# The one-hots of the neighbour table made plain on VectorE and weighted on ScalarE, with the record scatters tied more loosely

## The edit

VectorE makes one plain lane one-hot for 8 columns in a single instruction of 128x1024 (`bare_hot`, three buffers), where it made 16 weighted ones of 128x128. ScalarE makes the 16 weighted ones from it, with the value as the scale of its activation, one group ahead of its part of the projections; its projection code is otherwise what it was, cut in the same pieces as TensorE's. The ring of the one-hots has 4 buffers for 5. `RANK_LAG` goes from 14 to 24. All semaphores of the sort but two are cleared by SyncE in the middle of the edge stage and released after it.

```diff
@@ -52,11 +52,12 @@
 REC = 2 + 2 * EDGE_DIM
 EPS = 1e-5
 TC = 8
-TBUF = 5
+TBUF = 4
+BARE = 3
 PIECES = 3 + CH
 PLEAD = 3
 APARTS = 8
-RANK_LAG, PLACE_LAG = 14, 10
+RANK_LAG, PLACE_LAG = 24, 10
 HALF = 64
 ABOVE = 65536.0
 
@@ -258,6 +259,7 @@
             off_i = o.sb("off_i", [2 * HALF, EC], I32)
             off_b = o.sb("off_b", [2 * HALF, EC], BF16)
         lane_hot = [m.sb(f"lane_hot{b}", [P, TC, 2, P], F16) for b in range(TBUF)]
+        bare_hot = [m.sb(f"bare_hot{b}", [P, TC, P], F16) for b in range(BARE)]
         col_hot = [m.sb(f"col_hot{b}", [P, TC, NCOL], F16) for b in range(TBUF)]
         w_u = m.sb("w_u", [P, KD, HID])
         u_out = [m.sb(f"u_out{b}", [P, CH * P]) for b in range(2)]
@@ -289,6 +291,7 @@
         s_high, s_low = m.sem("s_high"), m.sem("s_low")
         s_first = m.sem("s_first")
         s_order, s_scat = m.sem("s_order"), m.sem("s_scat")
+        s_bare, s_weighed = m.sem("s_bare"), m.sem("s_weighed")
         s_hot, s_hot_used, s_table = m.sem("s_hot"), m.sem("s_hot_used"), m.sem("s_table")
         s_w, s_u2b, s_x = m.sem("s_w"), m.sem("s_u2b"), [m.sem(f"s_x{b}") for b in range(2)]
         s_ln = m.sem("s_ln")
@@ -425,32 +428,54 @@
                                attr[:, :].rearrange("p (c w) -> p c w", w=EDGE_DIM)[:, part, :],
                                ACT.Copy).then_inc(s_high, 1)
 
...
+            def weigh(g):
+                act.wait_ge(s_bare, g + 1)
+                if g >= TBUF:
+                    act.wait_ge(s_hot_used, g - TBUF + 1)
+                for j in range(TC):
+                    for k in range(2):
+                        last = act.activation(lane_hot[g % TBUF][:, j, k, :], bare_hot[g % BARE][:, j, :], ACT.Copy,
+                                              scale=val[:, k, TC * g + j:TC * g + j + 1])
+                last.then_inc(s_weighed, 1)
+
+            def transposed(c, n):
+                if c > 0 and n == 0:
                     act.wait_ge(s_pq, node_product(c, 0, 0))
...
+                a, b = TURNS[n]
+                act.wait_ge(s_tr, 3 * c + n + 1)
+                act.activation(xtc[:, :, a * P:b * P].rearrange("p k (t n) -> p k t n", n=P),
+                               tr[:, 0:(b - a) * KD * P].rearrange("p (t k n) -> p k t n", k=KD, n=P),
+                               ACT.Copy).then_inc(s_xt, 1)
+
+            def projected(c, t):
+                n = CH * c + t
...
+            weigh(0)
+            for g in range(EC // TC):
+                if g + 1 < EC // TC:
+                    weigh(g + 1)
+                if 0 <= g - PLEAD < PIECES * NCH:
+                    c, at = divmod(g - PLEAD, PIECES)
+                    if at < len(TURNS):
+                        transposed(c, at)
+                    else:
+                        projected(c, at - len(TURNS))
 
         def sort_vector(dve):
             step = Chain(dve, s_dve)
@@ -616,6 +641,7 @@
             step.link(dve.tensor_copy(col[:, :, 0], hi_i[:, :]))
             dve.wait_ge(s_low, APARTS)
 
+            lane_iota = p_iota[:, 0:P].rearrange("p (a n) -> p a n", a=1)
             cols_iota = p_iota[:, 0:NCOL].rearrange("p (a n) -> p a n", a=1)
 
             def normalize(c):
@@ -639,19 +665,20 @@
                                   col[:, TC * g:TC * g + TC, :].to_broadcast([P, TC, NCOL]),
                                   ALU.is_equal).then_inc(s_dve, 1)
                 step.n += 1
-                for j in range(TC):
-                    c = TC * g + j
-                    for k in range(2):
-                        last = dve.scalar_tensor_tensor(
-                            out=lane_hot[b][:, j, k, :], in0=p_iota[:, 0:P], scalar=lane[:, c:c + 1],
-                            in1=val[:, k, c:c + 1].to_broadcast([P, P]), op0=ALU.is_equal, op1=ALU.mult)
-                last.then_inc(s_hot, 1)
+                col_done = step.n
+                if g >= BARE:
+                    dve.wait_ge(s_weighed, g - BARE + 1)
+                dve.tensor_tensor(bare_hot[g % BARE][:, :, :], lane_iota.to_broadcast([P, TC, P]),
+                                  lane[:, TC * g:TC * g + TC].rearrange("p (c a) -> p c a", a=1).to_broadcast([P, TC, P]),
+                                  ALU.is_equal).then_inc(s_bare, 1)
+                dve.wait_ge(s_dve, col_done)
+                dve.sem_inc(s_hot, 1)
 
             for g in range(EC // TC):
                 if g % PIECES == 0 and g // PIECES < NCH:
                     normalize(g // PIECES)
                 hot(g)
-            dve.wait_ge(s_hot, EC // TC)
+            dve.wait_ge(s_bare, EC // TC)
             step.link(dve.tensor_scalar(own_row[:, :], C.part_f[:, :], float(EARLY_NODES // P), float(-NPAD // 2), ALU.mult, ALU.add))
             dve.wait_ge(s_table, 2)
             step.link(dve.tensor_scalar(C.dloc[:, :], acc[1][:, 0:NCOL], 0.0, own_row[:, 0:1], ALU.is_equal, ALU.mult))
@@ -693,6 +720,7 @@
             def place(g):
                 b = g % TBUF
                 pe.wait_ge(s_hot, g + 1)
+                pe.wait_ge(s_weighed, g + 1)
                 for j in range(TC):
                     for k in range(2):
                         last = pe.matmul(acc[k][:, 0:NCOL], lane_hot[b][:, j, k, :], col_hot[b][:, j, :], start=False,
@@ -760,6 +788,7 @@
             edge_of_table(False)
 
         sort = Names()
+        sort.done_sems = [sem for sem in m.sems if sem not in (s_first, s_scat)]
         sort.sync, sort.gpsimd, sort.scalar = sort_sync, sort_gpsimd, sort_scalar
         sort.vector, sort.tensor = sort_vector, sort_tensor
         return sort
@@ -837,6 +866,9 @@
                     if at == 0 and n - 1 + RB < NBLOCK:
                         sp.wait_ge(s_add, BT * n)
                         records(n - 1 + RB)
+                    if g == NGS // 2:
+                        for sem in sort.done_sems:
+                            sp.sem_clear(sem)
                 for b in range(AB):
                     sp.wait_ge(s_flush[b], 16 * (NGS // AB))
 
@@ -991,6 +1023,8 @@
                     if g > 0:
                         sums(g - 1)
                 sums(NGS - 1)
+        for sem in sort.done_sems:
+            nc.release_semaphore(sem)
 
 
 def load_own_buckets(nc, eng, ap, most):
```

More of the change, by code:

```diff
@@ L426, in sort_scalar @@
                                ACT.Copy).then_inc(s_high, 1)
-            for c in range(NCH):
-                if c > 0:
-                    act.wait_ge(s_pq, node_product(c, 0, 0))
[L431 to L453, removed]
@@ new lines, in projected @@
+            def projected(c, t):
+                n = CH * c + t
+                act.wait_ge(s_pq, node_product(c, t, 0) + 1)
+                if n >= 2:
+                    act.wait_ge(s_pst[n % 2], 32 * (n // 2))
+                act.activation(p_out[n % 2][:, :], pq[node_product(c, t, 0) % 4][:, :], ACT.Copy).then_inc(s_taken, 1)
+                act.wait_ge(s_pq, node_product(c, t, 1) + 1)
+                if n >= 2:
+                    act.wait_ge(s_qst[n % 2], 16 * (n // 2))
+                act.activation(q_out[n % 2][:, :], pq[node_product(c, t, 1) % 4][:, :], ACT.Copy).then_inc(s_taken, 1)
+                for e in range(U_BEFORE[t], U_BEFORE[t + 1]):
+                    k, (a, b) = e // 2, HALVES[e % 2]
+                    done = KH // 2 * c + k // 2
+                    act.wait_ge(s_pq, update_product(c, e) + 1)
+                    if done > 0:
+                        act.wait_ge(s_ust[k % 2], 16 * done)
+                    act.activation(u_out[k % 2][:, a * P:b * P], pq[update_product(c, e) % 4][:, 0:(b - a) * P], ACT.Identity,
+                                   bias=b_u[:, k:k + 1]).then_inc(s_taken, 1)
```

## The program it belongs to

```python
x = x + gnn(layernorm(x), edge_index, edge_attr_16)          # L0, one message layer over 53125 edges
x = x + moe_ffn(layernorm(x))                                # L0
x = x + sage_sage(layernorm(x), edge_index)                  # L1, two neighbour averages
x = x + top_k_ffn(layernorm(x))                              # L1

# L0 gnn: i = edge_index[0] (src), j = edge_index[1] (dst)
h = relu(concatenate([nodes[i], nodes[j], edge_features]) @ mW1 + mb1)
messages = h @ mW2 + mb2
aggregated = segment_sum(messages, i, 3125)
u = relu(concatenate([nodes, aggregated]) @ uW1 + ub1)
gnn = nodes + u @ uW2 + ub2

# one neighbour average of L1, done twice
agg = segment_sum(x[src], tgt, 3125) / maximum(deg, 1)
sage = agg @ W_l + b_l + x @ W_r
```

## Where the time went without the edit

| what | value |
|---|---|
| time, median of 3 (lowest to highest) | 2976.88 us (2973.86 to 2979.23) |
| the profiled execution: time, span | 2971.24 us, 2969.0 us |
| busy over the span: PE, DVE, ACT, POOL | 84%, 70%, 26%, 61% |
| record scatters L410 on POOL | x416, 409.5 us busy, 984 ns each |
| one-hot of the tile L638 on DVE, 128x3712 | x52, 4010 ns each |
| one-hot of the lane L645 on DVE, 128x128 | x832, from 129.0 to 589.0 us |
| 200 to 300 us: busy PE, DVE, ACT, POOL | 80.13, 99.18, 15.68, 74.43 us |
| 700 to 800 us (edge stage): busy PE, DVE, ACT, POOL | 100.00, 77.69, 70.58, 69.98 us |

### Its profile

The page is one execution under the profiler, slowest core; times in us unless marked ns, Lnnn a source line. Parts: engine busy times, 40 slices in busy tenths (PEclk is TensorE's granted clock), DMA queues, the critical chain, the costliest instruction groups (busy, mean ns, idle before and its releaser), DMA issues. The chain is left out here.

```text
span 2969.0 us, 35216 instructions
## 1 busy us (share of the span) xinstructions
PE 2485.4 (84%) x8644; PEld 1445.1 (49%) x8644; DVE 2065.8 (70%) x4653; ACT 779.7 (26%) x2019; POOL 1809.9 (61%) x1880
## 2 busy tenths in 40 slices
PE   5478888799999999989998858888777777787899
PEld 2133334245555555546666545555343444443577
DVE  8999999977777777744535656666654444444888
ACT  1011111067777767743222310000010000000232
POOL 4777776767676767740037757777547777777200
PEclk8789999889999999999999979999888777776799
DMA  9212222469999999982057665556343333333001
GB/s 267 84 56 77 83 72 87 149 183 267 265 268 263 264 267 263 267 247 95 26 154 201 201 195 169 168 169 169 96 135 106 105 106 106 105 106 105 22 1 45
DMA packets 238393, 446.46 MB, mean 150 GB/s; under 512 B 47451, under 2 KB 129005, under 8 KB 237999
## 3 DMA queue, kind: packets, MB, share of 16 engines
q0 software_dynamic: 96288, 254.83, 32.3%
q1 hardware_dynamic: 136416, 184.09, 19.0%
q10 hardware_dynamic: 5488, 5.28, 0.6%
HBM read 320.06 MB, written 126.13 MB: 150 GB/s over the span
## 5 line engine op out<-in xcount | busy, mean ns | idle before, releaser
L1746 POOL DMA_INDIRECT nbr_yg<-y_d,gidx x763 | 721.9, 946 | 243.6 <-PE nbr_sum L1856 124.9
L1856 PE MATMUL nbr_sum<-nbr_yg,nbr_hot 128*128 128x258 f32 x1526 | 599.9, 501 | 221.9 <-DMA nbr_yg<-y_d,gidx 175.2
L1794 DVE TENSOR_TENSOR nbr<-nbr_sum,nbr 128x258 f32 x763 | 323.5, 424 | 434.0 <-PE nbr_sum L1856 415.0
L855 POOL DMA_INDIRECT qg<-q_d,rb x480 | 480.0, 1000 | 205.5 <-DVE hb L941 102.8
L1856 PEld LDWEIGHTS nbr_sum<-nbr_yg,nbr_hot 128*128 128x128 f32 x1526 | 297.6, 231 | 507.7 <-DMA nbr_yg<-y_d,gidx 198.2
L410 POOL DMA_INDIRECT recs_d<-recs,slot_src x416 | 409.5, 984 | 164.4 <-issue 130.2
L972 PE MATMUL p_sum<-hb,wide 128*96 128x512 f32 x960 | 450.8, 591 | 0.1
L901 ACT ACTIVATE hb<-hb 128x512 f32<-128x512 f32 x480 | 296.7, 630 | 202.2 <-DVE hb L941 199.3
L941 DVE TENSOR_TENSOR hb<-p_h,qg 128x512 f32<-128x512 f32 x480 | 312.4, 680 | 26.5 <-DMA qg<-q_d,rb 21.6
L1244 POOL DMA_INDIRECT n_ahead<-y_d,gidx x165 | 158.1, 958 | 265.6 <-DMA y_d<-n_y 198.6
L698 PE MATMUL acc<-col_hot,lane_hot 128*128 128x464 f16 x832 | 205.2, 409 | 117.1 <-DVE lane_hot L645 117.1
(11 more groups left out here) (320 smaller groups left out, 3381.7 us busy)
## 6 DMA issues: line engine op xcount, KB each, us to landing
agg_d<-agg SPq DMA_DIRECT2D x240, 192.4 KB, 5.4
msg_d<-n_ahead SPq DMA_DIRECT2D x165, 128.0 KB, 2.9
nbr_ys<-msg_d SPq DMA_DIRECT2D x165, 128.0 KB, 2.7
nbr_yg<-y_d,gidx POOLq DMA_INDIRECT x763, 2.8
p_low<-p_d SPq DMA_DIRECT2D x11, 768.0 KB, 12.3
recs_d<-fill SPq DMA_DIRECT2D x16, 510.0 KB, 17.1
rb<-recs_d SPq DMA_DIRECT2D x60, 136.0 KB
qg<-q_d,rb POOLq DMA_INDIRECT x480, 5.7
```

The lines of the kernel that those rows point to most:

```text
L855: pool.indirect_dma_start(qg[t % QB][:, :], None, S.q[:, :], bass.IndirectOffsetOnAxis(ap=rb[n % RB][:, t % BT, 1:2].bitcast(U32), axis=0) ...
L1746: pool.indirect_dma_start(yg[n % YB][:, 0:D], None, S.y[:, :], bass.IndirectOffsetOnAxis(ap=C.gidx[:, FROM + n:FROM + n + 1], axis=0)).the ...
L1794: dve.tensor_tensor(nbr, p_sum[t % SUMS][:, 0:W], nbr, ALU.add).then_inc(s_acc, 1)
L1856: pe.matmul(p_sum[t % SUMS][:, 0:W], hot[t // BT % HOTS][:, column, :], rows[:, :], start=True, stop=True).then_inc(s_sum, 1)
```

## On the chip

Change in run time: -0.54%.

| | before | after |
|---|---|---|
| median | 2976.88 us (5 runs, 2973.86 to 2979.65) | 2960.92 us (5 runs, 2958.85 to 2963.02) |
| ratio, with its 95% interval | 1 | 0.9946 (0.9935 to 0.9958) |
| the profiled execution: time, span | 2971.24 us, 2969.0 us | 2963.02 us, 2960.8 us |
| DVE, ACT, PE busy | 2065.8, 779.7, 2485.4 us | 1909.6, 1019.1, 2468.8 us |
| last product of the table begins | 592.5 us | 509.9 us |

The kernel became 16.0 us faster (0.54%), where 29 us were forecast. The two profiled executions differ by 8.2 us only.

A forecast was written before the change was run, and what follows sets the result against it. The prediction took GpSimd's scatter chain to set the edge stage's start, with the table off the path; waits of 24 to 34 us go, 2976.9 - 29 = 2948 us, 8 times in 10 between 2940 and 2964 us.

The forecast's parts named there:

- the table's early end is mostly slack: Table stage: TensorE sets the pace, table ends 60 to 80 us sooner, at about 520 us; off the path except freeing scatters.
- the way to a slower kernel, in which they take turns: Table stage: ScalarE and TensorE alternate, about 11 us a group for 8.9; kernel about 3020 us; slower given chance 0.05.
- the scatters end last: End of table stage: GpSimd's scatters, 47.53 to 612.93 us, a chain of 565 us, set when the edge stage starts.
- the split of P, 20 us of TensorE and VectorE behind the table: Before the edge stage: P is loaded and split before the last record lands, as the projections also end earlier.
- the 9.6 us that the larger RANK_LAG takes away: GpSimd's scatter chain: the wait for the ranks, 9.6 us, goes with the larger RANK_LAG.
- the sum of the waits, 29 us: Scatter chain: 24 us of waits surely go, up to 34 us with unexplained ones; 29 us taken off 2976.9 us.
- The waits for ranks and table, 24 us in the forecast: Scatter chain: 14.1 us for the table's progress and 10.2 us for the ranks, both removed surely.
- 534 us floor: Scatter chain: 409.5 us of GpSimd instructions plus about 125 us of fixed 0.30 us gaps, untouched by the change.
- The "unexplained" 6 to 10 us of issue: Scatter chain: part of the 130.2 us called issue, above 0.30 us each, about 6 to 10 us, might go too.

## Looking back

### Why the prediction was right in its direction and too large in size

**The main cause.** The kernel is 16.0 us faster (2960.92 us for 2976.88) because the edge stage starts sooner: by VectorE's first instruction of it 16.3 us (601.16 us for 617.41), by its first addition 14.3 us (606.18 us for 620.47), by its 101st 11.6 us, in one profiled execution of each kernel. Before, that start was held by two chains of nearly equal length: the table with the split of P behind it (VectorE free at 617.4 us), and the scatters (records in SBUF at 614.95 us) with the first gathers of Q behind them. The change shortened the first by 82 us and the second by 13.8 us. The gain is what the second allows: 13.8 us, and the lead that the first had had, 2.5 us at the first one-hot and 0.5 us at the first addition. Leaving out 40 of the 416 scatters from the changed kernel took another 51.0 us off its time, which shows that the scatters alone bind now.

**Right: the table's early end is mostly slack.** The prediction had TensorE set the pace and the table end at about 520 us, with most of that off the path. The last product began at 509.9 us for 592.5 us; 82.6 us sooner bought 16 us. That is 10 us earlier than forecast: the forecast took over TensorE's busy share of the kernel before, 80.13 of 100 us, and its products became shorter (359 ns for 408) at a granted clock of 0.99 for 0.91. ScalarE and TensorE overlapped: between 130 and 510 us PE was busy 334.66 of 380 us and ACT 298.79 us, so the way to a slower kernel, in which they take turns, did not come about.

**Wrong: "the scatters end last", in the kernel before.** They ended second, 2.5 us before the table's chain by the first one-hot and 0.5 us by the first addition. This looks small, but it turns the credit round. With the scatters of the old kernel freed of all their waits, the last one started 15.8 us sooner and the kernel took 2974.59 us for 2976.84, a ratio of 0.9994 (0.9984 to 1.0003): nothing. The step that failed is to call VectorE's work in the table stage off the path because a longer chain was seen beside it. The prediction had the split of P, 20 us of TensorE and VectorE behind the table, done before the last record lands. That is so in the changed kernel (535.2 us, and the record at 599.1); in the kernel before, of which it says nothing here, the split was the last thing done.

**Right as a wait, not shown as a gain: the 9.6 us that the larger RANK_LAG takes away.** The prediction counted it together with the waits for the table. With only RANK_LAG raised in the kernel before the wait for the ranks fell from 10.2 to 0.6 us, the wait for the table rose from 14.1 to 19.9 us, and the kernel took 2975.96 us. With the one-hots moved nothing absorbs the wait any more: the old RANK_LAG took 2964.00 us (ratio 0.9960, 0.9946 to 0.9975), the new one 2960.92 us (0.9946, 0.9935 to 0.9958). The difference of 3 us is not clear of the intervals.

**Mis-sized: the sum of the waits, 29 us where 13.8 us came off.** Three terms, taken from the starts of the 416 scatters one by one:

- The waits for ranks and table, 24 us in the forecast, hold the usual gap of 0.30 us 16 times, and the forecast counted that gap a second time in its 534 us floor. Net of it they were 9.3 and 10.2 us, 19.5 us in all. All of it went.
- The "unexplained" 6 to 10 us of issue were forecast to go with them. They did not: they are three stalls of 3.01, 3.52 and 3.03 us, each 113 scatters apart, and every run has them at the same three scatters.
- In the changed kernel these stalls took 4.42, 4.94 and 6.01 us, 5.8 us more. 19.5 - 5.8 = 13.7 us, against 13.8 us measured on the landing of the last record.

So of the 29 us, 24 us of named waits were worth 19.5 and the other 5 were worth -5.8. That 2960.92 us still lies in the forecast's 2940 to 2964 us owes something to luck: the lead of the table's chain, which the forecast did not know of, added 0.5 to 2.5 us to the gain, and the upper end is 3 us away.

### What to carry to other kernels

When an engine is busy 99% of a stage, look at the end of the stage and follow back every input of the next stage to when it was ready, with the work that still stands behind it (here the split of P behind the table). If two chains end within a few microseconds of one another, shortening one is worth next to nothing: the kernel gains only as far as the slower of the two has moved. A head start given to an engine that is paced by another one is handed back at the next wait. Measure the start of a stage at an instruction that already runs at the stage's steady pace as well as at its first one: here the first one-hot moved 16.3 us and the 101st addition 11.6 us.

Subtract the usual gap from a wait before calling it a saving, and list the starts one by one before treating unnamed idle time as removable. The Trainium skill, Perfetto Trace Analysis, section "GPSIMD Engine Instruction", advises to time GpSimd by the spacing of starts of consecutive instructions and not by the reported duration; in this case that spacing (1.27 to 1.28 us, against a duration of 0.97 us) gives the 51 us that 40 scatters were worth.

### What the runs showed of the hardware that was not expected

In the chain of 416 scatters, each an indirect DMA on GpSimd, three have a longer gap before them in all six profiles: after scatters 113, 226 and 339. Timeline of POOL in the kernel after (start us, us, idle us before):

```profile
198.74 0.97 POOL L413 DMA_INDIRECT recs_d<-recs,slot_src  x1 [4.42 <-issue]
...
348.88 0.98 POOL L413 DMA_INDIRECT recs_d<-recs,slot_src  x1 [4.94 <-issue]
...
499.97 0.96 POOL L413 DMA_INDIRECT recs_d<-recs,slot_src  x1 [6.01 <-issue]
...
653.92 0.94 POOL L887 DMA_INDIRECT qg<-q_d,rb  x1 [2.43 <-issue]
```

The last line is a fourth one, again 113 indirect DMAs on, and this one is a gather of the edge stage. With 40 scatters left out the first three stay where they are (scatters 113, 226, 339), and the fourth comes 40 gathers later, at 657.85 us (1.50 us): still 113 indirect DMAs after the third. So the stall goes by the number of indirect DMAs that GpSimd has issued and not by the place in the program. In the profiles of the kernels before and after, no further one shows at this distance.

The sums of the first three were 9.6 us before, 15.4 us after, 12.4 us in the kernel before with all waits of the scatters loosened, 12.4 us with only RANK_LAG raised in the kernel before, 9.5 us with the one-hots moved and the old RANK_LAG, and 14.4 us with forty scatters less. They were about 9.5 us in the two profiled kernels with RANK_LAG 14 and 12.4 to 15.4 us in the four with 24, and do not follow where the one-hots are made. Both pairs of kernels that differ in RANK_LAG alone go the same way, but there is one profile of each, and no reason for it in the traces. What happens in the stalls, and whether RANK_LAG or chance sets their length, stays open.

ScalarE's 832 instructions of 128x128 were cheaper than their mean of 392 ns says: together they keep it busy for 247.5 us, 297 ns each, so neighbours overlap in time. VectorE made 128x1024 in 1215 ns. TensorE, VectorE and ScalarE idled for 66 to 73 us ahead of the edge stage, with TensorE at a granted clock of 0.50 in that stretch. From the memset after the last record to the first product with P it took 3.9 us, as in the kernel without forty scatters, where TensorE was idle for 17.7 us and its clock 0.50 as well. So 50 us more of idleness cost nothing at this point. Whether the low clock itself costs anything these two cannot tell, as both had it.

The clearing of the sort's semaphores in the middle of the edge stage was not tried by itself, but it falls between VectorE's 101st addition and TensorE's last sum of the stage. That stretch took 546.4, 543.9 and 544.6 us in the three kernels that clear them (after; with the old RANK_LAG; without forty scatters) and 544.6, 545.3 and 544.4 us in the three that do not, so no cost of it shows above 2 us.
